# Row fetches by SyncE and ScalarE in a period of ten positions, with ScalarE's sigmoids at a later place

## The edit

The numbers of tiles that SyncE and ScalarE fetch are a table of ten positions: 56 tiles in ten in place of 55. The loops of SyncE, GpSimd, TensorE and ScalarE have bodies of ten positions instead of two; VectorE's loop stays at two. The semaphores of the row fetches are counted over the ten positions. ScalarE fetches two groups ahead of its first pair of sigmoids instead of one, three instead of two ahead of the second pair, and six instead of four ahead of the last; the rest follows.

```diff
-ROW_TILES = (6, 5)
+ROW_TILES = (6, 5, 6, 5, 6, 5, 6, 5, 6, 6)
+PERIOD = len(ROW_TILES)
...
-        sp_begun = sem("sp_begun")
-        sp_gathered = [[sem(f"sp_gathered{p}_{g}") for g in range(GROUPS[p])] for p in range(2)]
-        act_begun = sem("act_begun")
-        act_gathered = [[sem(f"act_gathered{p}_{g}") for g in range(GROUPS[p])] for p in range(2)]
+        sp_gathered = [[sem(f"sp_gathered{p}_{g}") for g in range(max(GROUPS[p::2]))] for p in range(2)]
+        act_gathered = [[sem(f"act_gathered{p}_{g}") for g in range(max(GROUPS[p::2]))] for p in range(2)]
...
-            with nc.Fori(0, S // 2, engines=[mybir.EngineType.SP], hint_back_edge=True) as i:
-                for par in range(2):
-                    s = 2 * i + par
+            with nc.Fori(0, S // PERIOD, engines=[mybir.EngineType.SP], hint_back_edge=True) as i:
+                for j in range(PERIOD):
+                    s = PERIOD * i + j
+                    par = j % 2
...
-            with nc.Fori(0, S // 2, engines=[mybir.EngineType.Pool], hint_back_edge=True) as i:
-                for par in range(2):
-                    pool.wait_ge(rows_free, 2 * i + par + 1)
-                    pool.wait_ge(ids_ready, 2 * i + par + 1)
+            with nc.Fori(0, S // PERIOD, engines=[mybir.EngineType.Pool], hint_back_edge=True) as i:
+                for j in range(PERIOD):
+                    par = j % 2
+                    pool.wait_ge(rows_free, PERIOD * i + j + 1)
+                    pool.wait_ge(ids_ready, PERIOD * i + j + 1)
                     pool.sem_inc(gather_begun, 1)
-                    for t in range(POOL_TILES[par]):
+                    for t in range(POOL_TILES[j]):
...
+                def by_now(rows_of):
+
+                    every = sum(rows_of(k) for k in range(par, PERIOD, 2))
+                    return i * (16 * every) + 16 * sum(rows_of(k) for k in range(par, j + 1, 2))
...
-                        for q in sp_gathered[par]:
-                            pe.wait_ge(q, (i + 1) * (16 * GROUP))
-                        for q in act_gathered[par]:
-                            pe.wait_ge(q, (i + 1) * (16 * GROUP))
+                        for g in range(GROUPS[j]):
+                            pe.wait_ge(sp_gathered[par][g], by_now(lambda k: GROUP if g < GROUPS[k] else 0))
+                            pe.wait_ge(act_gathered[par][g], by_now(lambda k: GROUP if g < GROUPS[k] else 0))
...
-                fetch_list(s + 1, 1 - par, count)
-                fetch(1 - par, range(0, 1))
+                act.wait_ge(rows_free, s + 2)
+                act.sem_inc(gather_begun, 1)
+                act.wait_ge(act_ids_loaded[1 - par], (8 * PERIOD) * i + 16 * ((j + 1) // 2 + 1))
+                act.sem_inc(gather_begun, 1)
+                fetch(coming, 0, 2)
                 sigmoids1_early(s)
-                fetch(1 - par, range(1, 2))
+                fetch(coming, 2, 3)
                 sigmoids1_late(s)
-                fetch(1 - par, range(2, 4))
+                fetch(coming, 3, 6)
                 sigmoids2(s)
-                fetch(1 - par, range(4, GROUPS[1 - par]))
+                fetch(coming, 6, GROUPS[coming])
```

More of the change, by code:

```diff
@@ L62, in din_kernel @@
     UNBIAS = float(B) / float(B - 1)
-    assert 4 * M2 == P and 2 * D == P and 4 * H1 == P and 8 * H2 == P and S % 2 == 0
+    assert 4 * M2 == P and 2 * D == P and 4 * H1 == P and 8 * H2 == P and S % PERIOD == 0 and PERIOD % 2 == 0
     with ExitStack() as ctx:
@@ L284, in _ @@
                     sp.wait_ge(rows_free, s + 1)
-                    sp.wait_ge(sp_ids_loaded[par], 16 * i + 16)
-                    sp.sem_inc(sp_begun, 1)
-                    for g in range(GROUPS[par]):
+                    sp.sem_inc(gather_begun, 1)
+                    sp.wait_ge(sp_ids_loaded[par], (8 * PERIOD) * i + 16 * (j // 2 + 1))
+                    sp.sem_inc(gather_begun, 1)
+                    for g in range(GROUPS[j]):
                         _, starts = nc.values_load_multi_w_load_instructions(
@@ L292, in _ @@
                         for n, start in enumerate(starts):
-                            lane, t = divmod(g * GROUP + n, ROW_TILES[par])
-                            sp.dma_start(rows[lane:lane + 1, par, POOL_TILES[par] + t, :].bitcast(U8),
+                            lane, t = divmod(g * GROUP + n, ROW_TILES[j])
+                            sp.dma_start(rows[lane:lane + 1, par, POOL_TILES[j] + t, :].bitcast(U8),
                                          table_bytes[bass.ds(start, ROW)].rearrange("(a b) -> a b", a=1)
@@ L366, in mlp_query, with step @@
                           ).then_inc(mlp_query_done, 1)
-            def step(i, par, last=False):
-                s = 2 * i + par
+            def step(i, j, last=False):
+                s = PERIOD * i + j
+                par = j % 2
+                def by_now(rows_of):
+                    every = sum(rows_of(k) for k in range(par, PERIOD, 2))
+                    return i * (16 * every) + 16 * sum(rows_of(k) for k in range(par, j + 1, 2))
                 def projection(c):
@@ L383, in step @@
                     if c < CHUNKS - 1:
-                        pe.wait_ge(gathered[par][c], (i + 1) * (16 * CHUNK_TILES))
+                        pe.wait_ge(gathered[par][c], by_now(lambda k: CHUNK_TILES))
                     else:
-                        pe.wait_ge(gathered[par][c], (i + 1) * (16 * (CHUNK_TILES - ROW_TILES[par])))
-                        for q in sp_gathered[par]:
-                            pe.wait_ge(q, (i + 1) * (16 * GROUP))
-                        for q in act_gathered[par]:
-                            pe.wait_ge(q, (i + 1) * (16 * GROUP))
+                        pe.wait_ge(gathered[par][c], by_now(lambda k: CHUNK_TILES - ROW_TILES[k]))
+                        for g in range(GROUPS[j]):
+                            pe.wait_ge(sp_gathered[par][g], by_now(lambda k: GROUP if g < GROUPS[k] else 0))
+                            pe.wait_ge(act_gathered[par][g], by_now(lambda k: GROUP if g < GROUPS[k] else 0))
                     if c >= 2:
@@ L432, in step @@
                 mm.then_inc(scores_in_psum, 1)
[L434 to L438, removed]
+            with pe.Fori(0, S // PERIOD - 1) as i:
+                for j in range(PERIOD):
+                    step(i, j)
+            for j in range(PERIOD):
+                step(S // PERIOD - 1, j, j == PERIOD - 1)
             def mlp1(c):
@@ L517, in sigmoids2, with fetch @@
                 sigmoid(1, s, 1, z2)
[L519 to L525, removed]
+            def fetch(j, first, end):
+                par = j % 2
+                for g in range(first, end):
                     _, starts = nc.values_load_multi_w_load_instructions(
@@ L530, in fetch, with step @@
                     for n, start in enumerate(starts):
-                        lane, t = divmod(HALF[par] + g * GROUP + n, ROW_TILES[par])
-                        act.dma_start(rows[lane:lane + 1, par, POOL_TILES[par] + t, :].bitcast(U8),
+                        lane, t = divmod(HALF[j] + g * GROUP + n, ROW_TILES[j])
+                        act.dma_start(rows[lane:lane + 1, par, POOL_TILES[j] + t, :].bitcast(U8),
                                       table_bytes[bass.ds(start, ROW)].rearrange("(a b) -> a b", a=1)
                                       ).then_inc(act_gathered[par][g], 16)
-            def step(s, par, count, another):
+            def step(i, j, another=True):
+                s, par, coming = PERIOD * i + j, j % 2, (j + 1) % PERIOD
                 if another:
@@ L554, in _ @@
             act.wait_ge(table_ready, 32)
[L555 to L560, removed]
+            act.wait_ge(rows_free, 1)
+            act.wait_ge(act_ids_loaded[0], 16)
+            act.sem_inc(gather_begun, 1)
+            fetch(0, 0, GROUPS[0])
+            with nc.Fori(0, S // PERIOD - 1, engines=[mybir.EngineType.Activation], hint_back_edge=True) as i:
+                for j in range(PERIOD):
+                    step(i, j)
+            for j in range(PERIOD - 1):
+                step(S // PERIOD - 1, j, j < PERIOD - 2)
             def mlp_query_bias(c):
@@ L797 @@
     row_ids = np.zeros((width + LOOKAHEAD, 2, half), x.dtype)
-    for par, n in enumerate(ROW_TILES):
-        listed = ids[par::2, :, -n:].reshape(-1, 2, n * P // 2)
-        row_ids[par::2, :, :n * P // 2] = listed
+    for j, n in enumerate(ROW_TILES):
+        row_ids[j::PERIOD, :, :n * P // 2] = ids[j::PERIOD, :, -n:].reshape(-1, 2, n * P // 2)
     arrays = {"ids": ids, "row_ids": row_ids.reshape(width + LOOKAHEAD, 2 * half)}
```

## The program it belongs to

```
def dice(x, alpha):
    norm = (x - x.mean(axis=0)) / jnp.sqrt(x.var(axis=0, ddof=1) + EPS)
    p = jax.nn.sigmoid(norm)
    return alpha * x * (1.0 - p) + x * p
mask = (behaviors > 0).astype(jnp.float32)[..., None]
query = emb[x[:, -1]]
ub = emb[behaviors] * mask
q = jnp.broadcast_to(query[:, None, :], ub.shape)
feat = jnp.concatenate([q, ub, q - ub, q * ub], axis=-1)
h = dice(feat @ au_W1 + au_b1, au_a1)
h = dice(h @ au_W2 + au_b2, au_a2)
score = h @ au_W3 + au_b3
interest = (ub * score * mask).sum(axis=1)
comb = jnp.concatenate([interest, query], axis=-1)
m = jax.nn.relu(comb @ mlp_W1 + mlp_b1)
m = jax.nn.relu(m @ mlp_W2 + mlp_b2)
out = jax.nn.sigmoid((m @ mlp_W3 + mlp_b3)[:, 0])
```

## Baseline

| | before |
|---|---|
| time, median of 3 runs | 30902.64 us (30900.6 to 30903.92) |
| time of the profiled execution | 30875.05 us |
| span of the profile | 30872.9 us |
| POOL busy | 23237.6 us (75%) |
| DVE busy | 15411.3 us (50%) |
| PE busy | 13549.9 us (44%) |
| ACT busy | 1569.5 us (5%) |
| chain that ended last | POOL 74%, issue 24% |
| row fetches issued by SyncE, by ScalarE | 70400, 70400 |
| indirect gathers issued by GpSimd for rows | 24500 |

### Profiler output for the unedited kernel

The page is one execution under the profiler, slowest core; times in us unless marked ns, Lnnn a source line. Parts: engine busy times, 40 slices in busy tenths (PEclk is TensorE's granted clock), DMA queues, the critical chain, the costliest instruction groups (busy, mean ns, idle before and its releaser), DMA issues.

```text
span 30872.9 us, 439739 instructions
## 1 busy us (share of the span) xinstructions
PE 13549.9 (44%) x37120; PEld 5691.3 (18%) x37120; DVE 15411.3 (50%) x27254; ACT 1569.5 (5%) x1367; POOL 23237.6 (75%) x24632
## 2 busy tenths in 40 slices
PE   3444444444444444444444444444444444444444
PEld 1111111111111111111111111111111111111112
DVE  3454545454545454545454454545454545454555
ACT  0000000000000000000000000000000000000000
POOL 7777777777777777777777777777777777777776
PEclk7666666666666666666666666666666666666666
DMA  3222222222222222222222222222222222222221
GB/s 64 29 29 29 29 29 29 29 29 29 29 29 29 29 29 29 29 29 29 29 29 29 29 29 29 29 29 29 29 29 29 29 29 29 29 29 29 29 29 25
DMA packets 1107156, 911.90 MB, mean 30 GB/s; under 512 B 682451, under 2 KB 709348, under 8 KB 1103652
## 3 DMA queue, kind: packets, MB, share of 16 engines
q0 software_dynamic: 788096, 808.59, 14.8%
q10 hardware_dynamic: 141618, 44.21, 3.2%
q1 hardware_dynamic: 174338, 33.60, 3.2%
HBM read 883.56 MB, written 26.29 MB: 29 GB/s over the span
## 4 chain that ended last, share of the span: by engine, by line
POOL 74%; issue 24%; ACTq 0%; PE 0%; DVE 0%; POOLq 0%; DMA 0%; ACT 0%; DVEq 0%
POOL rows L320 74%; POOL interest L309 0%; ACTq L532 0%; ACTq L526 0%; PE z_ps L377 0%; PE z_ps L379 0%; PE stat_ps L453 0%; PE z_ps L446 0%; PE score_ps L431 0%; PE turned L332 0%; POOLq L314 0%; DVE z_ps L754 0%; PE score_ps L462 0%; DMA rows<-masked_emb 0%; DVE interest L742 0%
## 5 line engine op out<-in xcount | busy, mean ns | idle before, releaser
L320 POOL DMA_INDIRECT rows<-masked_emb,ids_ok x24500 | 23115.9, 944 | 7479.6 <-issue 7479.6
L646 DVE COPY featT<-turned 128x512 f32<-128x512 f32 x3200 | 2211.3, 691 | 9530.7 <-PE turned L332 9309.0
L377 PE MATMUL z_ps<-featT,w_row 128*64 128x512 f32 x6400 | 4366.6, 790 | 4264.7 <-DVE featT L646 4264.7
L332 PE MATMUL turned<-ident,rows 128*128 128x128 f32 x12800 | 2667.0, 348 | 5381.5 <-DMA rows<-masked_emb,ids_ok 4821.5
L379 PE MATMUL z_ps<-prodT,wparts 128*64 128x512 f32 x6400 | 3970.9, 722 | 0.0
L332 PEld LDWEIGHTS turned<-ident,rows 128*128 128x128 f32 x12800 | 1813.6, 177 | 8331.5 <-DMA rows<-masked_emb,ids_ok 6006.6
L420 PE MATMUL z_ps<-gate,w 128*64 128x512 f32 x3200 | 1676.7, 1035 | 3498.3 <-DVE hidden L725 2347.1
L708 DVE TENSOR_SCALAR turned<-turned,one_minus,alphas 128x1024 f32<-128x1024 f32 x600 | 811.2, 1352 | 3433.4 <-ACT turned L500 3433.4
L431 PE MATMUL score_ps<-w,hidden 128*128 128x8 f32 x6400 | 1399.1, 362 | 2559.4 <-DVE hidden L713 2559.4
L754 DVE TENSOR_TENSOR z_ps<-rows,score_ps 128x512 f32<-128x512 f32 x3200 | 2207.0, 695 | 103.6
L647 DVE TENSOR_TENSOR prodT<-turned,queryT 128x512 f32<-128x512 f32 x3200 | 2178.8, 681 | 0.0
(11 more groups left out here) (62 smaller groups left out, 4984.6 us busy)
## 6 DMA issues: line engine op xcount, KB each, us to landing
rows<-masked_emb SPq DMA_DIRECT2D x70400, 0.2 KB
rows<-masked_emb ACTq DMA_DIRECT2D x70400, 0.2 KB
rows<-masked_emb,ids_ok POOLq DMA_INDIRECT x24500, 3.4
masked_emb<-emb ACTq DMA_DIRECT2D x1, 25000.0 KB
ids_raw<-ids SPq DMA_DIRECT2D x202, 64.0 KB
sp_ids<-byte_ids SPq DMA_DIRECT2D x201, 1.5 KB
act_ids<-byte_ids ACTq DMA_DIRECT2D x200, 1.5 KB
interest<-emb,query_ids POOLq DMA_INDIRECT x128
```

Source lines behind the costliest of these rows:

```text
L320: pool.indirect_dma_start(rows[:, par, t, :], None, masked_emb, bass.IndirectOffsetOnAxis(ids_ok[:, par, t:t + 1], 0)).then_inc(gathered[p ...
L332: last = pe.transpose(turned[:, c % 2, r * P:(r + 1) * P], src[:, 2 * r:2 * r + 2, :].rearrange("p t d -> p (t d)"), ident[:, :])
L377: pe.matmul(z, w_row[:, :], featT[:, c % RING, :], start=True, stop=False)
L646: dve.tensor_copy(featT[:, c % RING, :], turned[:, c % 2, :]).then_inc(chunk_copied, 1)
```

## A guess before measuring

GpSimd's indirect gathers were taken to bound the kernel from first position to last. Twenty fewer at 1.2488 us each take 25.0 us off 30,902.6 us, giving 30,877.6 us; predicted 30,878 us, range 30,855 to 30,900 us.

## Timing with the edit

Slower: a run takes 0.64% more time than it did.

| | before | after |
|---|---|---|
| time, median | 30901.62 us (4 runs, 30899.35 to 30903.92) | 31097.47 us (4 runs, 31096.49 to 31099.27) |
| ratio | | 1.0064, 95% interval 1.0052 to 1.0076 |
| span of the profile | 30872.9 us | 31097.4 us |
| gathers issued by GpSimd | 24500 | 24480 |
| row fetches issued by SyncE and ScalarE together | 140800 | 143360 |

The kernel is 0.64% slower; 30,878 us had been predicted.

A forecast was written before the change was run, and what follows sets the result against it.

The forecast's parts named there:

- the value of the 20 gathers: GpSimd's path: 20 fewer gathers at 1.2488 us each, busy and issue time together, save 25.0 us.
- if the two fetching engines keep up: SyncE and ScalarE: ten positions take 1,441 and at most 1,442 us, under GpSimd's 1,528.5 us.
- ScalarE's waits turn into fetching: ScalarE's later sigmoids: after two groups the shift is mostly there, so waits of 7.4 and 11.6 us become fetching.
- three lists of six tiles in a row: Positions 8, 9 and 0: each takes a few microseconds over GpSimd's 152.4 us, regained at the next list of five.
- The strongest way to the other side: ScalarE, still waiting 11.4 us per position, becomes the pace: 1,556 us per ten positions, about 550 us more, 31,430 us.

## Looking back

### Why the prediction was wrong

It forecast 30,878 us, no change beyond 0.2%, and the kernel took 31,097.5 us against 30,901.6, ratio 1.0064. A tile is 128 rows, a group 32 rows, and ten positions are one turn of the table of tiles; GpSimd fetches a tile by one gather, SyncE and ScalarE fetch a row by one DMA.

**The main cause.** With 56 instead of 55 tiles in ten positions, SyncE and ScalarE ask for 7,168 single-row fetches in the 1,528.5 us in which GpSimd issues its gathers, 4.69 in a microsecond. Beside the gathers the rows land at 4.65 in a microsecond at most once they queue, so ten positions take 7,168 / 4.653 = 1,540.5 us, and 20 x 1,540.5 us with the 277 us of start and tail of the kernel before are 31,088 us (10 us under the measured time; start and tail themselves grew by 37 us). Before, 7,040 rows in 1,530 us were 4.60, just under the limit. The rows of both engines queue together, and with them one sixteenth of every gather. When they land late, TensorE gets the last chunk of a position late, VectorE frees the row buffer late, and GpSimd waits for it (198.3 us in the trace, none before). The runs that show it, each with its ratio to the kernel before of its own set of runs: with the table alone put back to 55 tiles the kernel took 30,891.8 us (ratio 1.0002); with SyncE leaving out two groups in each position, at 56 tiles, 30,861.9 us (0.9992); with the 56 tiles in another order 31,094.6 us (1.0067); with half of the gathers left out 29,130.5 us (0.943, one run), and 4.98 rows landed in a microsecond.

**Not contradicted: the value of the 20 gathers.** They were put at 25.0 us. GpSimd's busy and issue time shrank by 10.7 us only, as the mean gather took 1.2494 us in place of 1.2488. With two groups of rows left out by SyncE in each position the kernel ended 23.7 us ahead of the one before, the size that was forecast, but with an interval that takes in 1.

**Wrong: the step "if the two fetching engines keep up".** This is the step that failed. It was answered with the engines' issue time alone: some 1,441 us for SyncE and 1,442 us for ScalarE, against GpSimd's 1,528.5 us. Those sums hold for issuing without a backlog (with half of the gathers left out, where the rows landed within 1.4 us in the mean, the kernel took 29,130 us, 1,443 us for ten positions by (29,130 - 277) / 20). They leave out the landing. The term that was missing is 7,168 rows at 0.215 us each, 1,541 us, longer than GpSimd's and than those of the two issuing engines. It could have been suspected from the trace before: there the delay from issue to landing was 0.9 us at times but 4.3 us in the mean, and over 12.0 us for the slowest 1% of the rows. It fell only where one of the two engines paused: of the 411 falls by over 0.7 us from one stretch of 10 us to the next (2,000 to 28,000 us), none was in two stretches in which each engine issued 18 rows or more. ScalarE's timeline of the kernel before shows such a pause ahead of a sigmoid:

```profile
15452.94 9.99 ACTq L532 DMA_DIRECT2D rows<-masked_emb  x32
15482.67 1.21 ACT L500 ACTIVATE turned<-hidden,shift,rstd 128x1024 f32<-128x1024 f32 x1 [106.22 <-DVE shift L698]
```

ScalarE stood idle for 19.7 us (15462.93 to 15482.67), and the delay fell from some 5 us to 0.9 us. So the idle time that the change meant to fill with fetches was also the time in which the queue emptied.

**Wrong: "ScalarE's waits turn into fetching".** Two groups ahead of the sigmoids take some 28 us with the load of the list. But TensorE could turn the last chunk only 28.6 us after ScalarE's last issue, and the shift was ready some 11 us after that. ScalarE stood idle for 11.65 us in a list of six tiles; before, it was 11.6 us in the list that the forecast went by (and 19.7 us in the next such list: that pair of lists took 310.0 us, not 302.2). Three groups ahead of the sigmoids cut the idle time to 5.8 us and the kernel took 31,103.8 us (ratio 1.0070): issuing slowed down in its place, SyncE's 384 fetches from 150.9 to 162.3 us.

**Wrong: that three lists of six tiles in a row each cost "a few microseconds", regained at the next list of five.** Two of ScalarE's three took 171 us each, and nothing was regained; where nothing queued, with half of the gathers left out, ScalarE took 154 us for such a list. The row of three wasn't to blame: with the 56 tiles in an order without it the kernel took 31,094.6 us.

**The strongest way to the other side** was named as ScalarE becoming the pace through its waits, at 31,430 us. The side was right. The 550 us that it added are two and a half times the 220 us by which the forecast was missed, and the mechanism holds only in part: with the sigmoids back behind one group, ScalarE's waits did add time on top of the limit (31,205.3 us, ratio 1.0106), but with fewer waits the limit stayed.

**A rule of the Trainium skill that bears on it.** The Trainium skill, "Trainium Kernel Development and Optimization", section Key Constraints, says that DMAs issued from SyncE, ScalarE and GpSimd all run on the same 16 DMA engines and interleave. The kernels with fewer SyncE rows (ScalarE's delay from 18.9 to 1.6 us) and with half of the gathers (rows landed from 4.65 to 4.98 in a microsecond) agree with it.

The Trainium skill, "DMA: Bandwidth & Descriptors", section Why a DMA increments its semaphore by 16 and not by 1, adds that a DMA from SyncE or ScalarE which uses fewer than 16 engines uses the lowest-numbered ones. In the trace each row fetch is a single packet of 256 bytes, so it uses one. By the page's rule all row fetches of both queues would then run on one and the same engine, which would be why 4.65 rows of 256 bytes in a microsecond, 1.2 GB/s, can be the most, while the 16 engines are busy for 23% of the time in the mean. The trace doesn't name the engine that moved a packet, but it agrees: while rows queued, one of the 16 packets of each gather fell behind with them, by 12 gathers at the median, and the other 15 did not.

How the engine's time would divide can be estimated from the traces. With a backlog and no gathers 5.80 rows landed in a microsecond, 0.172 us for a row. Beside 0.80 gathers in a microsecond 4.65 rows then take 0.80 of each microsecond, and 0.20 is left for 0.80 packets of gathers, 0.25 us for one.

### What to carry to other kernels

Where work is shifted from one DMA issuer to others, compare three rates and not two: what the issuers can issue, what the consumer asks for, and what lands. In the kernel before, the delay from issue to landing rose to 12 us and more and fell only while an issuer paused; that was the sign of a path near its limit, though the mean DMA share was 21%. If the balance is that close (4.60 against 4.65 in a microsecond), one more tile in ten positions turns a saving of 25 us into a loss of 196. An engine's issue time without a backlog isn't its time with one: SyncE's 384 fetches stretched from 150.9 to 162.3 us. And an engine's idle time can be of use to another queue: here it was when the rows caught up.

### What the runs showed that had not been expected

The delay grew to about 25 us and hardly further (99% of rows below 25.5 us after, 25.8 us with three, four and seven groups ahead of the sigmoids): from there on issuing slowed down, the longest single issue of SyncE in the stretch from 10,000 to 20,000 us going from 0.745 to 1.242 us. The trace's summary of the operations on `rows`, kernel after, that stretch (ns min, median, max):

```profile
L295 SPq DMA_DIRECT2D rows<-masked_emb x23285: 224/228/1242, 10001.3 to 19999.9; - x200
L535 ACTq DMA_DIRECT2D rows<-masked_emb x23258: 213/214/928, 9999.8 to 19999.7; - x199
L322 POOL DMA_INDIRECT rows<-masked_emb,ids_ok x7950: 939/945/962, 10000.3 to 19999.7; - x199
...
DMA to landing us min/median/max: 3.3/3.4/22.0
```

The median issue hardly moved, so a median hides such a limit. Gathers of GpSimd landed late as well, 22.0 us at the most against 13.2 before. Here too the median, 3.4 us in both, hides it: the 8 gathers of a chunk share a semaphore, and the view counts its 128 completions in their order, so that only the last gather of a chunk shows the delay. In the kernel after, the 128th completion came 18.0 us behind the 120th at the median of 1,600 chunks, against 4.6 us before and 1.9 us with two groups left out by SyncE.

Beside the gathers rows landed at 4.63 to 4.67 in a microsecond once they queued, in each of the three traces sorted above, but at 4.88 in the stretches with half of the gathers left out in which none queued. Why the rate is lower with a backlog stays open. So does the cause of the 37 us more of start and tail.
